# Negated, scaled row maxima of the attention softmax made by ScalarE in front of the exponentials instead of by VectorE

### Which function is being tuned?

```python
def _L0_attn_ref(x, wq_codes, wq_scales, bq, wk_codes, wk_scales, bk, wv_codes, wv_scales, bv, wo_codes, wo_scales, bo):
    B, S, D = x.shape                       # 4, 256, 256
    q = _mxfp4_matmul(x, wq_codes, wq_scales) + bq
    k = _mxfp4_matmul(x, wk_codes, wk_scales) + bk
    v = _mxfp4_matmul(x, wv_codes, wv_scales) + bv
    q = q.reshape(B, S, NUM_HEADS, HEAD_DIM)
    k = k.reshape(B, S, NUM_HEADS, HEAD_DIM)
    v = v.reshape(B, S, NUM_HEADS, HEAD_DIM)
    scores = jnp.einsum('bqhd,bkhd->bhqk', q, k) / jnp.sqrt(jnp.float32(HEAD_DIM))
    attn = jax.nn.softmax(scores, axis=-1)
    out = jnp.einsum('bhqk,bkhd->bqhd', attn, v).reshape(B, S, NUM_HEADS * HEAD_DIM)
    return _mxfp4_matmul(out, wo_codes, wo_scales) + bo
```

### What was edited?

VectorE's scaling of the row maxima (one instruction for each unit, 64 in all) is taken out, together with its wait for the maxima. ScalarE does the same arithmetic: directly in front of the two exponentials of the unit it waits for the maxima, multiplies them by -SCALE with one `Copy` activation of 128x2 elements, and then waits for its own result as it waited for VectorE's.

```diff
@@ -533,6 +533,8 @@
 
                 if within(i, t, 2):
                     k = t % 2
+                    act.wait_ge(rowmax_ready, n + 3)
+                    act.activation(negmax[k][:, :], rowmax[k][:, :], ACT.Copy, scale=-SCALE).then_inc(negmax_ready, 1)
                     act.wait_ge(negmax_ready, n + 3)
 
                     positive(act, pt_ready, n + 1)
@@ -637,9 +639,6 @@
                     k = t % 2
                     dve.wait_ge(score_ready, n + 3)
                     dve.tensor_reduce(rowmax[k][:, :], score[k][:, :, :], AX.X, ALU.max).then_inc(rowmax_ready, 1)
-                    dve.wait_ge(rowmax_ready, n + 3)
-                    dve.tensor_scalar(negmax[k][:, :], rowmax[k][:, :], -SCALE, None, ALU.mult)\
-                       .then_inc(negmax_ready, 1)
 
                 if within(i, t, 5):
                     c = t + 5
```

### What did one profiled run look like?

One profiled execution on the slowest core, in us unless ns is written; L12 is line 12 of the kernel. 1 busy time (PEld: TensorE's weight loads), 2 busy tenths in 40 slices (PEclk: granted clock), 3 DMA queues, 4 the chain that ended last, 5 costly groups with the idle time before them and its releaser, 6 DMA issues. The chain is left out here.

```text
span 515.2 us, 9081 instructions
## 1 busy us (share of the span) xinstructions
PE 418.8 (81%) x2737; PEld 374.1 (73%) x2737; DVE 384.8 (75%) x720; ACT 242.1 (47%) x579; POOL 270.6 (53%) x326
## 2 busy tenths in 40 slices
PE   3498999899898998998989976996882543977884
PEld 2388989798787987988879866996772433766763
DVE  2493887978978879788787773447788988677586
ACT  2223757666557666566566563442403351165121
POOL 3381665746756567566574464687235040068243
PEclk9989999999999999999999998999877565889898
DMA  7635452331322513213200006200003000000010
GB/s 229 145 144 136 89 79 47 83 68 48 66 66 71 52 42 81 75 41 69 60 0 0 1 2 163 75 1 2 0 28 137 0 0 1 0 2 0 1 51 31
DMA packets 37383, 28.15 MB, mean 55 GB/s; under 512 B 6624, under 2 KB 36776, under 8 KB 36776
## 3 DMA queue, kind: packets, MB, share of 16 engines
q1 hardware_dynamic: 34736, 26.14, 20.3%
q0 software_dynamic: 2624, 1.72, 1.9%
HBM read 24.62 MB, written 3.22 MB: 54 GB/s over the span
## 5 line engine op out<-in xcount | busy, mean ns | idle before, releaser
L326 POOL TENSOR_SCALAR prob<-prob,rinv 128x256 f32<-128x256 f32 x128 | 67.8, 606 | 71.8 <-DVE rinv L659 71.8
L520 ACT ACTIVATE qk_hi<-proj,bias 128x512 fp32r<-128x512 f32 x64 | 44.0, 688 | 59.1 <-PE proj L399 58.9
L651 DVE SCALAR_TENSOR_TENSOR qk_lo<-proj,bias,qk_hi 128x512 fp32r<-128x512 f32 x64 | 47.8, 747 | 26.1 <-ACT qk_hi L520 25.4
L540 ACT ACTIVATE prob<-score,negmax 128x256 f32<-128x256 f32 x128 | 60.0, 480 | 0.1
L296 POOL TENSOR_TENSOR code<-code,scal 128x512 f32<-128x512 f32 x32 | 50.0, 1562 | 12.3 <-DMA scal<-in_L_attn_wk_scales 12.3
L397 PE MATMUL proj<-xt_hi,wqk_hi 128*128 128x512 f32 x128 | 52.2, 408 | 1.0 <-DVE qk_lo L651 1.0
L442 PE MATMUL ptp<-ident,prob 128*128 128x128 f32 x256 | 39.4, 276 | 15.2 <-POOL prob L326 15.2
L399 PE MATMUL proj<-xt_hi,wqk_lo 128*128 128x512 f32 x128 | 51.7, 404 | 0.0
L398 PE MATMUL proj<-xt_lo,wqk_hi 128*128 128x512 f32 x128 | 51.7, 404 | 0.0
L442 PEld LDWEIGHTS ptp<-ident,prob 128*128 128x128 f32 x256 | 30.0, 141 | 28.5 <-POOL prob L326 17.6
L641 DVE TENSOR_SCALAR negmax<-rowmax 128x2 f32<-128x2 f32 x64 | 48.6, 759 | 2.2
(11 more groups left out here) (242 smaller groups left out, 1349.5 us busy)
## 6 DMA issues: line engine op xcount, KB each, us to landing
table<-ot SPq DMA_DIRECT2D x1, 2052.0 KB, 6.7
code<-in_L_attn_wq_codes SPq DMA_DIRECT2D x16, 128.0 KB, 2.2
scal<-in_L_attn_wq_scales SPq DMA_DIRECT2D x64, 32.0 KB, 3.0
code<-in_L_attn_wk_codes SPq DMA_DIRECT2D x16, 128.0 KB, 3.4
scal<-in_L_attn_wk_scales SPq DMA_DIRECT2D x64, 32.0 KB, 3.8
code<-in_L_attn_wv_codes SPq DMA_DIRECT2D x8, 256.0 KB, 3.5
scal<-in_L_attn_wv_scales SPq DMA_DIRECT2D x32, 64.0 KB, 3.5
code<-in_L_attn_wo_codes SPq DMA_DIRECT2D x8, 256.0 KB, 2.6
```

The source lines that it names most:

```text
L326: pool.tensor_scalar(prob[k][:, q, :], prob[k][:, q, :], rinv[k][:, q:q + 1], 1.0, ALU.mult, ALU.mult).then_inc(prob_ready, 1)
L520: act.activation(qk_hi[par][:, m, half * 512:(half + 1) * 512], proj[QK_SLOT[t] % 2][:, :], ACT.Identity, bias=bias[:, bass.ds(m * HEADS + ...
L540: last = act.activation(prob[k][:, q, :], score[k][:, q, :], ACT.Exp, bias=negmax[k][:, q:q + 1], scale=SCALE, accum_out=rowsum[k][:, q:q ...
L651: dve.scalar_tensor_tensor(qk_lo[par][:, m, cols], proj[QK_SLOT[t] % 2][:, :], bias[:, bass.ds(m * HEADS + head, 1)], qk_hi[par][:, m, col ...
```

### How long did it take before?

| what | value |
|---|---|
| time, median of 3 runs (lowest to highest) | 520.02 us (518.71 to 521.11) |
| span of the profiled execution | 515.2 us |
| busy share of the span: PE, DVE, ACT, POOL | 81%, 75%, 47%, 53% |
| attention units in the trace (first to last `negmax`) | 38.5 to 304.9 us |
| PE busy in a stretch of 40 us of it (160 to 200 us) | 38.07 us |
| DVE, ACT, POOL busy in the same stretch | 34.50, 25.74, 25.45 us |
| granted TensorE clock in that stretch | 1.00 of full speed |

### What was expected?

The prediction took TensorE to bound the attention stage; 1.4 to 2.8 us of later scatters, less up to 1 us from earlier probabilities, made about +1.5 us, so 521.5 us, range 514 to 526.5 us.

### Did it help?

Slower: a run takes 0.76% more time than it did.

| | before | after |
|---|---|---|
| time, median of 8 runs each (lowest to highest) | 520.5 us (518.07 to 523.09) | 523.99 us (521.23 to 526.4) |
| ratio of after to before, 95% interval | | 1.0076 [1.0040, 1.0113] |
| span of the profiled execution | 515.2 us | 519.5 us |
| VectorE busy | 384.8 us | 335.1 us |
| ScalarE busy | 242.1 us | 254.2 us |

What follows compares the result with a forecast made beforehand.

Steps and rivals of the forecast that it cites:

- TensorE's stalls for the probabilities are the only place that can move the end: Attention stage: TensorE idles 13.0 us, 14 times, for GpSimd's probabilities; only changing those stalls can move the end.
- VectorE's 48 us of scaling were not on the path: VectorE: most of the 48.1 us removed was off the path; before a scatter the removal gives about 0.1 us.
- ScalarE's slack ahead of the next projection: ScalarE: about 1 us of idle time ahead of its next projection absorbs the added small instruction.
- The cost of the Copy, estimated at 0.3 us: ScalarE: each small instruction, nearest row 208 ns, costs 0.3 us a step with the wait for its own result.
- The slack between the cast and GpSimd, taken as 0.1 to 0.2 us: Weight cast to GpSimd, before a scatter: 0.3 us delay exceeds the slack by 0.1 to 0.2 us; 14 scatters, 1.4 to 2.8 us.
- Up to 1 us back from earlier probabilities: GpSimd's probabilities come earlier once VectorE's scaling is gone, which takes up to 1 us off the loss.
- The forecast of +1.5 us: Whole kernel: 1.4 to 2.8 us over 14 scatters, less up to 1 us from earlier probabilities, about +1.5 us.
- within 0.5%: Whole kernel: the outcome class of a time within 0.5%, chance 0.42, beside 0.30 faster and 0.28 slower.
- The other side: VectorE's scaling, 788 ns beside GpSimd, held GpSimd up; without it stalls halve by 6.5 us, to 513.5 us; no separate chance given.

### Why was the prediction right on the mechanism and short on the size?

The measured cause: in every second step ScalarE casts the high part of a weight tile behind its exponentials, and in two of every eight steps GpSimd needs that cast before it can make the low part, issue a scatter and deliver the probabilities on which TensorE waits. The new 128x2 Copy in front of the exponentials moves that cast back by 0.25 us. TensorE's stall behind the scatter grows by 0.22 to 0.25 us in the 13 steps where both traces record one, and a 14th step shows the same delay without a recorded stall; the attention ends 3.5 us later, and the kernel is slower by 0.76% [0.40%, 1.13%]. With an extra Copy ahead of those casts alone, in two steps of eight, and VectorE's work left as it was, the kernel took 1.0067 [1.0019, 1.0115] times the time before, and a stretch of the attention with 13 of the 14 steps took 239.17 us, against 236.06 us before and 239.27 us after the change. With the extra Copy in the six other steps the kernel took 0.9984 [0.9938, 1.0029] times and the stretch 236.18 us; with the change made in those six steps alone it was 0.9992 [0.9945, 1.0039] times and 236.32 us.

- **TensorE's stalls for the probabilities are the only place that can move the end.** Right. The lag between the two traces grows at the scatter steps and between them moves by less than 0.1 us: it is 0.25 us after the first, 3.49 us after the fourteenth, 3.46 us in the last pair, which casts no weights. The count of 14 came out right by luck: the waits of the kernel before listed 14, but one of them lay in the last pair, and one scatter step shows the lag of 0.23 us without a recorded stall.
- **VectorE's 48 us of scaling were not on the path.** Right. The changed kernel with that scaling put back on VectorE, for nobody's use, needs 239.13 us for a stretch of the attention that takes 239.27 us without it. What VectorE was relieved of came back as waiting for ScalarE's high parts, 63.8 us in place of 24.4 us.
- **ScalarE's slack ahead of the next projection absorbs the Copy in most steps.** Right: 48 extra Copies in the six steps of eight whose cast, if any, has no scatter behind it lengthened the stretch by 0.12 us.
- **The cost of the Copy, estimated at 0.3 us.** Nearly right: 208 ns for the instruction and 0.25 us from its start to that of the exponential that waits for it.
- **The slack between the cast and GpSimd, taken as 0.1 to 0.2 us.** This is the step that was mis-sized, and with it the sum. The prediction read the 0.18 us from the end of the cast (196.43 us) to the start of GpSimd's low part (196.61 us) as slack. It is not: after the change the cast ends at 198.12 + 0.62 = 198.74 us and the low part begins at 198.92 us, again 0.18 us later, although GpSimd's previous work had ended 0.33 us before. The kernel before already had the same gap where GpSimd was known to wait. There a cast ended at 189.74 + 0.62 = 190.36 us, and the low part for which GpSimd had idled 2.02 us began 0.18 us later. The gap is the hand-over from one engine to the next. In the other scatter step of a pair there was no slack to think of: the kernel before already showed GpSimd waiting 14.6 us, 7 times, for that step's cast, 2.07 us in the one at 214.61 us (the rows stand below). So nearly the whole 0.25 us counts, 14 x 0.25 = 3.5 us, against the 1.4 to 2.8 us of the prediction.
- **Up to 1 us back from earlier probabilities.** Wrong. In the step around 197 us, GpSimd finished the probabilities ahead of the low part 0.05 us earlier, counted from the start of the projection's high part (2.68 us in place of 2.73 us), and then waited for the cast: 2.3 us in 7 waits that the kernel before did not have. Most of that wait is the later cast and not the earlier probabilities, as it is 1.9 us with the Copy added ahead of those casts alone and VectorE's scaling kept. The forecast of +1.5 us was therefore short by 2 us. The largest chance, 0.42, stood on "within 0.5%", and the outcome fell in the class that had 0.28; that the time lay inside the range owes much to a range of 12.5 us.
- **The other side, that the scaling on VectorE held GpSimd up and that the stalls would halve.** It did not happen. The stalls grew, and with VectorE's scaling present or absent the stretch is the same within 0.14 us.

The rows of the kernel before in which GpSimd is known to have waited for a cast (idle time ahead in brackets):

```profile
189.74 0.62 ACT L491 CAST wqk_hi<-code 128x512 fp32r<-128x512 f32 x1
...
190.54 1.29 POOL L303 TENSOR_TENSOR wqk_lo<-code,wqk_hi 128x512 fp32r<-128x512 f32 x1 [2.02 <-ACT wqk_hi L491]
...
214.61 1.29 POOL L303 TENSOR_TENSOR wo_lo<-code,wo_hi 128x512 f32 x1 [2.07 <-ACT wo_hi L491]
```

### What carries over to other kernels?

Before a small instruction is moved to an engine that looks half idle, list what stands behind it in that engine's program and who waits for those results; the mean busy share (47% here) says nothing about the two steps in eight in which a cast behind it feeds another engine's critical chain. A gap between the end of a producer and the start of its consumer counts as slack only if the consumer was held by something else; compare it with the same gap where the consumer is known to have waited. And where a repeated delay is suspected, compare the starts of one recurring instruction in both traces: a lag that grows in equal stairs names the steps that make it.

### What did the runs show of the hardware?

One and the same scaling of 128x2 elements took VectorE 168 ns at the least, 744 ns at the median and 2326 ns at the most, while ScalarE's Copy of the same size took 203 to 223 ns. The 64 scalings of the kernel before fall into two groups. In 30 of them the scaling took 0.17 to 0.19 us. In the 34 others it took 0.69 us or more, began while GpSimd was at work, and ended 0.02 to 0.04 us behind the end of a GpSimd instruction. One of the longest:

```profile
200.06 1.47 POOL L326 TENSOR_SCALAR prob<-prob,rinv 128x256 f32<-128x256 f32 x2
200.50 2.32 DVE L641 TENSOR_SCALAR negmax<-rowmax 128x2 f32<-128x2 f32 x1
200.96 1.82 POOL L296 TENSOR_TENSOR code<-code,scal 128x512 f32<-128x512 f32 x1
```

VectorE's scaling ends at 202.82 us, just behind GpSimd's work on two groups of instructions, which ends at 202.78 us. The Trainium skill, "SBUF — State Buffer", section "Who interferes with whom", says that VectorE in a mode that uses its second port takes a port pair that it shares with GpSimd, that `tensor_scalar` can enter such a mode, and that whoever comes second is blocked for the whole instruction of the first. The ends of the 34 long scalings agree with that, though the one shown outlasted more than one GpSimd instruction; no run here isolated it. The long scalings cost nothing: with the Copy on ScalarE in place, the stretch of the attention took 239.13 us with VectorE's scaling kept and 239.27 us without it.

ScalarE's neighbours in the list can overlap. After the change:

```profile
196.50 0.57 ACT L527 CAST pt_hi<-ptp 128x512 fp32r<-128x512 f32 x1
...
196.96 0.22 ACT L537 ACTIVATE negmax<-rowmax 128x2 f32<-128x2 f32 x1
197.21 0.48 ACT L542 ACTIVATE prob<-score,negmax 128x256 f32<-128x256 f32 x1
```

The Copy starts at 196.96 us, 0.11 us before the cast ahead of it ends (196.50 + 0.57 us). The exponential behind the Copy waits for its result and starts 0.03 us after it ends, so that the Copy holds the list for 0.25 us. With the same overlap behind it, it would be 0.22 - 0.11, about 0.1 us, which is an estimate from these rows; no run left the wait out. The Trainium skill, "ScalarE: Activation LUTs", section "What ACT_TABLE_LOAD costs", gives 186 ns and 0.833 ns for each element of a partition for an activation with immediate scale and bias, which makes an estimate of 188 ns here. The trace has 203 to 223 ns, so the measured value is a little higher.
